# Codes of a 4-bit weight stage cast to bytes by GpSimd's transfers, in a ring of eight-tile slots

**Profile.** The page is one execution under the profiler, slowest core; times in us unless marked ns, Lnnn a source line. Parts: engine busy times, 40 slices in busy tenths (PEclk is TensorE's granted clock), DMA queues, the critical chain, the costliest instruction groups (busy, mean ns, idle before and its releaser), DMA issues. The chain is left out here.

```text
span 489.6 us, 10083 instructions; the slowest of 8 cores (476.9 to 489.6 us)
## 1 busy us (share of the span) xinstructions
PE 412.0 (84%) x3942; PEld 359.1 (73%) x3942; DVE 341.8 (70%) x520; ACT 272.1 (56%) x818; POOL 91.7 (19%) x89
## 2 busy tenths in 40 slices
PE   2849898779899687997896988889888899759996
PEld 2838787767687687996696987779778778647664
DVE  2787617367955998686488766657666667587796
ACT  1535623447565135673684378763778876527471
POOL 0453002367833220002000000000000000040652
PEclk9778688677878767799798799998999999979999
DMA  7999930446786229999999999999999999994001
GB/s 198 335 341 308 341 144 1 103 164 193 220 266 200 68 93 270 330 339 336 308 336 343 335 308 338 336 322 318 290 327 318 336 331 332 317 338 155 1 0 44
DMA packets 37715, 122.18 MB, mean 250 GB/s; under 512 B 7442, under 2 KB 7954, under 8 KB 37412
## 3 DMA queue, kind: packets, MB, share of 16 engines
q1 hardware_dynamic: 34434, 120.45, 75.3%
q10 hardware_dynamic: 3234, 1.09, 1.0%
HBM read 120.99 MB, written 0.52 MB: 248 GB/s over the span
## 5 line engine op out<-in xcount | busy, mean ns | idle before, releaser
L1597 PE MATMUL g_bank<-g_low_XH,ring 128*128 128x128 f16 x768 | 99.9, 230 | 20.9 <-DVE g_bank L1379 11.2
L1505 ACT ACTIVATE g_bank<-g_bank,tables_ST 128x128 f32<-128x128 f32 x284 | 78.6, 361 | 54.2 <-PE g_bank L1598 53.7
L1379 DVE TENSOR_TENSOR g_bank<-g_bank,tables_ST 128x512 f32<-128x512 f32 x119 | 78.6, 694 | 31.1 <-PE g_bank L1598 30.2
L1598 PE MATMUL g_bank<-g_low_XL,ring 128*128 128x128 f16 x768 | 99.8, 229 | 0.0
L1597 PEld LDWEIGHTS g_bank<-g_low_XH,ring 128*128 128x128 fp8e4 x768 | 78.6, 103 | 26.4 <-issue 11.1
L271 POOL TENSOR_TENSOR WL<-ring,WH 128x512 fp32r<-128x512 f32 x49 | 68.5, 1409 | 69.6 <-ACT WH L262 69.4
L1598 PEld LDWEIGHTS g_bank<-g_low_XL,ring 128*128 128x128 fp8e4 x768 | 79.4, 103 | 1.3 <-issue 1.2
L262 ACT ACTIVATE WH<-ring 128x512 fp32r<-128x512 f32 x105 | 62.3, 628 | 28.2 <-PE f_bank L293 10.9
L1597 PE MATMUL g_bank<-g_CH,ring 128*128 128x128 f16 x512 | 63.1, 221 | 10.7 <-ACT g_bank L1505 9.4
L1379 DVE TENSOR_TENSOR g_bank<-g_bank,tables_STO 128x512 f32<-128x512 f32 x78 | 52.4, 697 | 26.1 <-PE g_bank L1598 25.8
L271 DVE TENSOR_TENSOR WL<-ring,WH 128x512 fp32r<-128x512 f32 x56 | 55.2, 1022 | 19.7 <-ACT WH L262 19.7
(11 more groups left out here) (335 smaller groups left out, 756.3 us busy)
## 6 DMA issues: line engine op xcount, KB each, us to landing
ring<-in_g_stream SPq DMA_DIRECT2D x160, 512.0 KB, 11.2
ring<-in_m_stream SPq DMA_DIRECT2D x26, 512.0 KB, 19.2
ring<-in_f_stream SPq DMA_DIRECT2D x24, 512.0 KB, 16.4
ring<-in_a_stream SPq DMA_DIRECT2D x8, 512.0 KB, 15.0
residual<-in_x SPq DMA_DIRECT2D x4, 256.0 KB, 5.6
early<-in_a_read SPq DMA_DIRECT2D x1, 1024.0 KB, 12.0
early<-in_m_read SPq DMA_DIRECT2D x1, 1024.0 KB, 6.0
early<-in_g_scale_rows SPq DMA_DIRECT2D x1, 768.0 KB, 5.1
```

The lines of the kernel that those rows point to most:

```text
L1379: dve.tensor_tensor(scaled_to(c, k), blocks4(chain_bank(c)[:, :]), ratio(c, k).unsqueeze(2).broadcast_to([P, 4, P]), ALU.mult).then_inc(sc ...
L1505: last = act.activation(dst[:, j, :], src[:, j, :], ACT.Copy, scale=ratio(c, k)[:, j:j + 1])
L1597: pe.matmul(bank[:, cols], codes[:, cols], high[:, k, :], start=k == 0 and j == 0, stop=False, skip_group_check=True)
L1598: mm = pe.matmul(bank[:, cols], codes[:, cols], low_part[:, k, :], start=False, stop=True, skip_group_check=True)
```

**Timings so far.**

| | before |
|---|---|
| time, median of 2 runs | 486.56 us (484.37 to 488.75) |
| the profiled execution | 491.48 us, its slowest core's span 489.6 us |
| spans of the cores | 476.9 to 489.6 us |
| busy, slowest core | PE 412.0, DVE 341.8, ACT 272.1, POOL 91.7 us |
| read from HBM | 120.99 MB, 248 GB/s over the span |
| 200 to 240 us | DMA share 0.99, 334 GB/s, granted clock 0.89 |
| 360 to 400 us | DMA share 1.00, 330 GB/s, granted clock 1.00 |
| 460 to 490 us | DMA share 0.05, 18 GB/s |

**Computes.**

```python
def reference(x, pos_BxS, ctx_1024, ...):            # x: 4 x 128 x 2048
    x = x + _L0_xattn_ref(_layernorm(x), ...)         # attention (16 heads) and an MLP of 2048, both on 512 features
    x = x + _L0_attn_ref(_layernorm(x), scales..., qw...)
    x = x + _L0_ffn_ref(_layernorm(x), ...)           # base 2048x2048 product, plus rank-64 experts, top 2 of 16
    return x

def _L0_attn_ref(h, scales_q, ..., qw_q, qw_k, qw_v, qw_o):   # 32 heads, 8 key/value heads, head size 128
    def _dequant_matmul(x, qw, scales):               # qw: int32 codes 0..15, one scale for 128 rows of a column
        w = (qw.astype(float32) - 8.0) * jnp.repeat(scales, 128, axis=0)
        return x @ w
    q, k, v = (_dequant_matmul(h, qw, scales) for each of q, k, v)   # 2048 -> 4096, 1024, 1024 columns
    ... rope on q and k, causal softmax attention ...
    return _dequant_matmul(ctx, qw_o, scales_o)       # 4096 -> 2048
```

**Change tried.** The codes are no longer copied as integers by SyncE. GpSimd issues their loads, which read 32-bit integers in HBM and write one byte each to the ring; the host lays the stream out anew, in the same integers. A slot of the ring then holds eight tiles of codes in place of two, filled by two transfers of four tiles each, with a semaphore of their own. GpSimd issues the first 24 slots inside the MLP stage, between its low parts, and the other 16 at set points of the quantised stage. TensorE reads the codes as contiguous bytes. SyncE loads only the float streams, and holds those of the last stage back until 288 of the 320 code tiles are used. The products for the zero point wait for two semaphores once more.

```diff
--- before.py
+++ after.py
@@ -9,6 +9,7 @@
 BF16 = mybir.dt.bfloat16
 F8 = mybir.dt.float8e4
 I32 = mybir.dt.int32
+U8 = mybir.dt.uint8
 ALU = mybir.AluOpType
 ACT = mybir.ActivationFunctionType
 AXX = mybir.AxisListType.X
@@ -27,6 +28,8 @@
 
 GROUP = 2
 RING = 24
+CODE_TILES = 8
+CODE_LOADS = 2
 PART_SLOTS = 8
 ROUTING = (16, 28)
 POOL_FIRST = {"a": PART_SLOTS, "m": PART_SLOTS, "f": 3}
@@ -83,6 +86,9 @@
 
 G_ORDER = list(g_order())
 G_TILES = len(G_ORDER)
+PART_CODES = CODE_TILES // CODE_LOADS * NT
+CODE_SLOTS = G_TILES // CODE_TILES
+F_AFTER = 36 * CODE_TILES
 TABLES = 6 * 16
 
 
@@ -181,18 +187,20 @@
         self.streams = streams
         self.raw = [ctx.enter_context(nc.sbuf_tensor(f"ring{n}", [P, GROUP, NT], F32)) for n in range(RING)]
         self.loaded = [nc.alloc_semaphore(name=f"ring_loaded{n}") for n in range(RING)]
+        self.codes_loaded = [[nc.alloc_semaphore(name=f"codes_loaded{n}_{h}") for h in range(CODE_LOADS)] for n in range(RING)]
         self.hi_done = nc.alloc_semaphore(name="tile_hi_done")
         self.lo_done = {by_pool: nc.alloc_semaphore(name=f"tile_lo_done_{('vector', 'pool')[by_pool]}") for by_pool in (False, True)}
         self.used = nc.alloc_semaphore(name="tile_used")
         self.codes_used = nc.alloc_semaphore(name="codes_used")
 
-        self.low_of, self.freed, self.first_group, self.first_float = [], [], {}, {}
+        self.low_of, self.freed, self.first_group, self.first_float, self.is_codes = [], [], {}, {}, []
         codes, lows = 0, {False: 0, True: 0}
         for name, (dram, tiles, is_codes) in streams.items():
             self.first_group[name], self.first_float[name] = len(self.freed), len(self.low_of)
-            for g in range(tiles // GROUP):
+            for g in range(tiles // (CODE_TILES if is_codes else GROUP)):
+                self.is_codes.append(is_codes)
                 if is_codes:
-                    codes += GROUP
+                    codes += CODE_TILES
                     self.freed.append([(self.codes_used, codes)])
                 else:
                     for t in range(g * GROUP, (g + 1) * GROUP):
@@ -221,6 +229,15 @@
         self.WH = [arena.sb(f"WH{n}", [P, NT], F32R) for n in range(PART_SLOTS)]
         self.WL = [arena.sb(f"WL{n}", [P, NT], F32R) for n in range(PART_SLOTS)]
 
+    def uses(self, q):
+
+        return sum(self.is_codes[x] == self.is_codes[q] for x in range(q % RING, q + 1, RING))
+
+    def wait_free(self, eng, q):
+        if q >= RING:
+            for sem, count in self.freed[q - RING]:
+                eng.wait_ge(sem, count)
+
     def load(self, eng, name):
 
         names = list(self.streams)
@@ -228,27 +245,43 @@
         end = self.first_group[names[at]] if at < len(names) else len(self.freed)
         until = min(end + RING, len(self.freed))
         for q in range(self.issued, until):
-            if q >= RING:
-
-                for sem, count in self.freed[q - RING]:
-                    eng.wait_ge(sem, count)
+            if self.is_codes[q]:
+                continue
+            self.wait_free(eng, q)
             owner = [n for n in names if self.first_group[n] <= q][-1]
-            dram, _, is_codes = self.streams[owner]
-            dst = self.raw[q % RING][:, :, :]
-            eng.dma_start(dst.bitcast(I32) if is_codes else dst, dram[q - self.first_group[owner], :, :, :])\
-               .then_inc(self.loaded[q % RING], 16)
+            dram, _, _ = self.streams[owner]
+            if owner == "f":
+                eng.wait_ge(self.codes_used, F_AFTER)
+            eng.dma_start(self.raw[q % RING][:, :, :], dram[q - self.first_group[owner], :, :, :]).then_inc(self.loaded[q % RING], 16)
         self.issued = until
+
+    def load_codes(self, eng, j):
+
+        q = self.first_group["g"] + j
+        dram, _, _ = self.streams["g"]
+        self.wait_free(eng, q)
+        for h in range(CODE_LOADS):
+            eng.dma_start(self.code_bytes(q, U8)[:, h * PART_CODES:(h + 1) * PART_CODES], dram[CODE_LOADS * j + h, :, :])\
+               .then_inc(self.codes_loaded[q % RING][h], 16)
+
+    def code_bytes(self, q, dt):
+        return self.raw[q % RING][:, :, :].rearrange("p g n -> p (g n)").bitcast(dt)
 
     def wait_loaded(self, eng, name, t):
         q = self.first_group[name] + t // GROUP
-        eng.wait_ge(self.loaded[q % RING], 16 * (q // RING + 1))
+        eng.wait_ge(self.loaded[q % RING], 16 * self.uses(q))
+
+    def wait_codes(self, eng, t):
+        q = self.first_group["g"] + t // CODE_TILES
+        eng.wait_ge(self.codes_loaded[q % RING][t % CODE_TILES * NT // PART_CODES], 16 * self.uses(q))
 
     def tile(self, name, t):
         return self.raw[(self.first_group[name] + t // GROUP) % RING][:, t % GROUP, :]
 
     def codes(self, t):
 
-        return self.tile("g", t).bitcast(F8).rearrange("p (n f) -> p n f", f=4)[:, :, 0]
+        at = t % CODE_TILES * NT
+        return self.code_bytes(self.first_group["g"] + t // CODE_TILES, F8)[:, at:at + NT]
 
     def high(self, eng, name, t):
         n = self.first_float[name] + t
@@ -970,11 +1003,17 @@
             for n in range(4):
                 st.low(pool, "m", n)
             read.pool(pool)
+            codes = 0
             for n in range(4, M_TILES):
                 st.low(pool, "m", n)
+                if 2 * codes + 5 <= n - 6:
+                    st.load_codes(pool, codes)
+                    codes += 1
                 if JOIN_AT <= n < JOIN_AT + C * JOIN_EVERY and (n - JOIN_AT) % JOIN_EVERY == 0:
                     cols = slice((n - JOIN_AT) // JOIN_EVERY * FEAT, ((n - JOIN_AT) // JOIN_EVERY + 1) * FEAT)
                     pool.tensor_tensor(R[:, cols], R[:, cols], H[:, cols], ALU.add).then_inc(joined, 1)
+            for j in range(codes, RING):
+                st.load_codes(pool, j)
             pool.wait_ge(joined, C)
             write.pool(pool)
 
@@ -1338,14 +1377,21 @@
                 if n == 0:
                     pool.tensor_copy(ident16[:, :], ident[:, :]).then_inc(mask_set, 1)
                     pool.tensor_copy(mask16[:, :], mask[:, :]).then_inc(mask_set, 1)
+                    st.load_codes(pool, RING)
+            for j in range(RING + 1, RING + 8):
+                st.load_codes(pool, j)
 
             for i in range(2):
                 pool.wait_ge(rope_mult, i + 1)
                 dst = KT[:, 4 * i:4 * i + 4, :]
                 pool.tensor_tensor(dst, dst, turn[:, :, :], ALU.add).then_inc(k_rotated, 1)
 
+            for j in range(RING + 8, RING + 14):
+                st.load_codes(pool, j)
             pool.wait_ge(v_steps, O_INVERTED)
             pool.tensor_tensor(STO[:, :, 0:NH - 1], STO[:, :, 0:NH - 1], INVO[:, :, 1:NH], ALU.mult).then_inc(ratios_done, 1)
+            for j in range(RING + 14, CODE_SLOTS):
+                st.load_codes(pool, j)
 
         @block.vector
         def _(dve):
@@ -1579,8 +1625,8 @@
                         pe.wait_ge(rope_mult, ropes_until(old))
 
             def tile(n, c, k):
-                if n % GROUP == 0:
-                    st.wait_loaded(pe, "g", n)
+                if n * NT % PART_CODES == 0:
+                    st.wait_codes(pe, n)
                 if k == 0:
                     wait_bank(c)
                 else:
@@ -1609,6 +1655,9 @@
 
             def zero(c):
                 wait_scaled(pe, last_tile(c))
+                if c == K_SETS[0]:
+                    pe.wait_ge(rows_loaded, 16)
+                    pe.wait_ge(xs_copied, 1)
                 strip = slice(32 * (c % 4), 32 * (c % 4) + KD)
                 for j in range(4):
                     mm = pe.matmul(chain_bank(c)[:, j * P:(j + 1) * P], SN[strip, c // 4 * 4 + j, :], XS[strip, :],
@@ -2067,7 +2116,7 @@
     w = {m: x[:, ORIG] if m == "o" else x[ORIG] for m, x in w.items()}
     sc["o"] = sc["o"][:, ORIG]
     tiles = [_tile(w["o"], k, c - N_QKV) if c >= N_QKV else _tile(w[SETS[c][0]], k, SETS[c][1]) for c, k in G_ORDER]
-    out["g_stream"] = _stream(tiles)
+    out["g_stream"] = np.stack(tiles).reshape(-1, PART_CODES // NT, P, NT).transpose(0, 2, 1, 3).reshape(-1, P, PART_CODES)
     rows = np.zeros((P, -(-N_QKV // 4) * NT), np.float32)
     scales = []
     for at, (m, c) in enumerate(SETS):
```

**Outcome.** New time over old: 1.204, so slower.

| | before | after |
|---|---|---|
| time, median | 487.37 us (10 runs) | 586.77 us (11 runs) |
| span of the profiled execution's slowest core | 489.6 us | 586.2 us |
| busy, slowest core | PE 412.0, POOL 91.7 us | PE 411.5, POOL 132.7 us |
| mean granted clock, slowest core | 0.872 | 0.825 |
| read from HBM | 120.99 MB | 120.99 MB |

The ratio is 1.204, with a 95% interval of 1.199 to 1.209: 99 us more, for the same work of TensorE and the same bytes read. A ratio is estimated from all of these executions of both kernels, and need not equal the quotient of two medians. The page's slices of the span after show where they lie; each digit is the busy share of a slice of 14.7 us.

What follows compares the result with a forecast made beforehand. The prediction took TensorE not to wait for transfers in the quantised stage, its recorded waits being for ScalarE and VectorE. It summed 486.6 + 0 (deeper ring) + 4 (GpSimd's issues) to 490 us, with a range of 477 to 515 us.

Steps and rivals of the forecast that it cites:

- The step that failed: MLP stage: 42 issues against 22.7 us of GpSimd waits, 6 against 5.1 us; at 0.7 us each, some 6 us pushed out.
- The quantised stage does not wait for its loads, so a deeper ring gives 0 us: Quantised stage: TensorE waits for no transfer, so a ring of 192 tiles instead of 48 shortens nothing, 0 us.
- The issues on GpSimd push 6 us out, and 4 us reach the end: MLP stage: 29 us of issues meet 22.7 us of waits; some 6 us pushed out, about 4 us reach the end.
- A casting transfer that moves less than now: Code loads at 250 GB/s: quantised stage ends near 445 us, kernel near 503 us; strongest way to a clearly slower time.
- The chance of 0.36 for a slower kernel: Whole kernel: chance 0.36 of being slower by over 2%, beside 0.46 within 2% and 0.18 faster by over 2%.

**Why the prediction was wrong.**

**The main cause, which the prediction left out.** The kernel got 99 us slower (487.4 to 586.8 us) because GpSimd, as the issuer of the code loads, had issued 48 transfers of 1.05 MB in the MLP stage, of which 31 or 32, by core, had not landed when GpSimd's last operation there was done, and the end of a stage drains GpSimd until they have landed. TensorE stood idle for 97.9 us there, against 4.4 us before, and the restart came 2.9 us after the last landing on each of the eight cores. With the end of that stage closed by semaphores alone, without the drain, and every transfer still issued, the kernel took 492.0 us, 7 us more than the kernel before beside it (484.6 us) in place of 99 us. With 16 transfers in that stage in place of 48 it took 486.2 us, with 32 it took 533.3 us, so the wait follows their number.

**The step that failed** is the one that priced a transfer issued by GpSimd by its issue alone: 42 issues against 22.7 us of idle time, 6 more against 5.1 us, and nothing behind them. By leaving the stage's end out of the sum the prediction took it that a load still under way crosses it for free. That holds for SyncE's loads: in the kernel before, the last stage's loads moved 343 GB/s from 432 to 436 us (the last figure of the window below), while TensorE passed the barrier at the end of the quantised stage with a wait of 3.5 us.

```profile
432.00:436.00 4.00, 1.51 (x12) 1.54 (x12) 1.90 (x5) 1.47 (x3) 1.17 (x4) 0.95 1.01 343
PE f_bank L347 <- PEq L172: 3.5, 1, 3.5
```

It does not hold for GpSimd's. The same 16 plain loads late in the MLP stage cost 1.3% when SyncE issued them (490.2 us) and 5.9% when GpSimd did (513.0 us, of which 8.8 us were the issues). That many transfers would still be under way at the stage's end could be worked out beforehand: 48 transfers of 1.05 MB at 330 GB/s need over 150 us, and in the kernel before only 68 us lay between the first load of codes, at 103.6 us, and the start of the quantised stage, near 172 us. What could not be read there is that GpSimd waits for them.

The Trainium skill, page Perfetto Trace Analysis, section DMA Instruction — SWDGE (GPSIMD), says that the profiled end of such an instruction is the end of generating descriptors and not of moving data. The trace agrees that it is not the end of the moving: 0.54 us are shown for one, and 5.2 to 100.8 us passed until it landed.

**"The quantised stage does not wait for its loads, so a deeper ring gives 0 us"** was right. Its code products took 242.0 us before and 243.0 us after, with loads for 192 tiles issued ahead in place of 48, and 241.6 us with the drain gone. TensorE's waits there, 17.5 us for ScalarE and 13.4 us for VectorE, name no transfer. The last stage, whose loads began some 9 us later, counted from the start of the quantised stage, took 55.2 us against 54.8 us.

**"The issues on GpSimd push 6 us out, and 4 us reach the end"** had the right sign and too small a size. One issue took 0.54 us in the median where 0.7 us was estimated, yet the MLP stage grew by 6.9 us, and by 5.8 us with the drain gone. The 48 issues of the stage took 26.6 us on the slowest core. GpSimd's idle time between low parts fell from 22.7 to 7.1 us and the one before the tail from 5.1 to 0.9 us, so 19.8 us were absorbed; the other 6.8 us, an estimate from the slowest core of either trace, are about what the stage grew by. So the idle time did not all serve. The waits of TensorE's weight loads for GpSimd's low parts rose from 0.9 to 5.8 us, which fits issues that stand in GpSimd's queue ahead of low parts already due. This is most of what is left of the change without the drain, 1.2%. With a third of the issues the stage grew by 2.3 us.

**"A casting transfer that moves less than now"**, named as the strongest way to a slower time, did not happen: 85 GB/s written are 340 GB/s read, before the change it was 330 to 336. The chance of 0.36 for a slower kernel rested on this way above all, which did not come about, and the time that went with it was 503 us; that the kernel did get slower owes nothing to it. The Trainium skill, page HBM Reference, section Specifications (TRN2), puts a core's share at about 358 GB/s when both cores of a pair stream; the rate here, on eight cores with the cast, lies just under it.

**What to carry to other kernels.**

Before a load is moved to GpSimd, look for a stage's end behind it, where a block is closed, semaphores are cleared and all engines meet at a barrier (which of the three waits is open), and count how many bytes will still be under way there: that many at the transfers' rate is idle time for all engines. Either bound what is in flight at that point, which here gave back the 99 us as far as noise lets one tell (16 transfers, 486.2 us), or close the stage by semaphores alone (492.0 us). And ask first what waits for the loads: a ring four times as deep gave nothing, as TensorE never waited for the shallow one.

**What the runs showed of the hardware.**

- GpSimd's drain at a stage's end waits for its own transfers, cast or plain: 99.6, 46.6 and 6.1 us with 48, 32 and 16 casting transfers begun in the stage, 21.9 us with 16 plain ones of half the size begun at its very end. GpSimd's next operation came 2.9, 2.2 and 1.6 us after the last landing with 48, 32 and the 16 plain ones, the same on all eight cores. SyncE's transfers, at 286 GB/s over the same point, were not waited for: the last landed 16 to 17 us after the next stage had begun. The stage's end holds three instructions that could be the one that waits (the end of the block, the clearing of semaphores, the barrier); they were taken away together, and which of them waits was not tried.
- A cast from 32-bit integers to bytes cost the transfers no rate here: 340 GB/s read, 3.1 us for 1.05 MB, against 330 to 336 GB/s uncast. The profile shows a quarter of the rate, as it counts what is written.
- GpSimd's issue of such a transfer took 0.54 us, SyncE's of a plain one 0.33 us.
- TensorE's granted clock fell to 0.50, its level of 1.2 GHz, while it was idle. The code products behind that stop of 97.9 us took 243.0 us against 242.0 us, so it slowed what followed by 1 us at most.
